# Sums' load, product, output projection, router and the output's first terms of the third layer: five stages made one

### Which function is being tuned?

```python
xn = _layernorm(x, axis=-1)
x = x + _L3_attn_ref(xn, ...) + _L3_ffn_ref(xn, ...)

def _L3_attn_ref(X_embed, Wq, bq, Wk, bk, Wv, bv, Wo, bo):
    ...
    A = jax.nn.softmax(scores, axis=2)
    Out = jnp.einsum('neab,neax->neax', A, V)
    Out = Out.reshape(N, L, H)
    return Out @ Wo + bo

def _L3_ffn_ref(x, Wq, Wkv, Ws, Wo, bo):
    s = jax.nn.sigmoid(x @ Ws)
    vals, idx = jax.lax.top_k(s, TOPK)
    scores = jnp.zeros_like(s).at[bi, ti, idx].set(vals)
    ...
    attn = jax.nn.softmax(jnp.einsum('bhid,bhjd->bhij', q * scale, k), axis=-1)
    out = jnp.einsum('bhij,bhjd->bhid', attn, v)
    proj = jnp.einsum('bhtd,hde->bhte', out, Wo) + bo[None, :, None, :]
    return jnp.einsum('bhte,bth->bte', proj, scores)
```

### What was edited?

`finish_embedding` does the work of the five stages in one block. Ten of the sixteen loads of the sums are issued by SyncE and six by ScalarE. TensorE makes the router's scores first; VectorE makes the choice, then copies the turned scores, then multiplies the sums with `a` chunk by chunk. TensorE projects a chunk together with the biases of the kept heads into the same bank, VectorE adds bank and bias to `x`, and TensorE turns the chunk of `x` into token order, two chunks behind; ScalarE copies it out. The biases enter as one matmul of 512 columns for a chunk, where they were four matmuls of 128 columns. `acc` now lies in the place of `xn`.

```diff
--- before.py
+++ after.py
@@ -839,9 +839,9 @@
             qf = nc.dram_tensor("qf", (NH3 * DH3, T), F32).ap()
             kf = nc.dram_tensor("kf", (NH3 * DH3, T), F32).ap()
             vf = nc.dram_tensor("vf", (NH3, 128, NT, DH3), F32).ap()
-            embed_attention(nc, x, xn, C, W, io, qf, kf, vf)
-            acc = sc.sb("acc", [128, NT, D])
-            routed_attention(nc, x, xn, C, W, qf, kf, vf, acc)
+            acc, s = xn[:, :].rearrange("p (t d) -> p t d", d=D), sc.sb("s", [128, NT, NH3])
+            embed_attention(nc, x, xn, C, W, io, qf, kf, vf, s[:, :, :], acc)
+            dense_attention(nc, qf, kf, vf.rearrange("h p t d -> h p (t d)"), s, W["wo2"], C["ident"], acc)
             store(nc, [(io["out"].rearrange("(t p) d -> p t d", p=128), acc[:, :, :])])
 
 
@@ -2198,7 +2198,7 @@
                 collect(last, LOOP - 1)
 
 
-def embed_attention(nc, x, xn, C, W, io, qf, kf, vf):
+def embed_attention(nc, x, xn, C, W, io, qf, kf, vf, s, acc):
 
     with Scope(nc, "l3a") as sc:
         qd = nc.dram_tensor("q3_parts", (3, 128, T), BF16).ap()
@@ -2216,82 +2216,104 @@
         column_softmax_sums(nc, *(t.rearrange("q (c x) (e t) -> q x c e t", x=HD, t=128) for t in (qd, kd)), r_dram,
                             xn, [W[n] for n in ("FWq", "FWk", "FWv")],
                             [t.rearrange("(j d) t -> d j t", d=128) for t in (qf, kf)] + [vf.rearrange("h p t d -> p t h d")])
-        r = sc.sb("r", [128, T])
-        spread = r_dram.rearrange("e (c t) -> c e t", c=16)
-        load(nc, "load_r", [(r[c * HD:(c + 1) * HD, :].rearrange("x (e t) -> x e t", t=128),
-                             spread[c].unsqueeze(0).to_broadcast([HD, NT, 128])) for c in range(16)])
-        small(nc, "vr", [("dve", lambda e: e.tensor_tensor(a[:, :], a[:, :], r[:, :], ALU.mult))])
-        linear(nc, "l3o", [dict(terms=[(W["Wo"], a)], dst=x, by="dve", bias=W["bo"], add=x)])
-
-
-def route_top3(nc, src, router, tri, s):
-
-    with Scope(nc, "route3") as sc:
+        finish_embedding(nc, x, xn, a, r_dram, s, acc, C, W)
+
+
+def finish_embedding(nc, x, xn, a, r_dram, s, acc, C, W):
+
+
+
+
+    QS, SP_LOADS = NT // 4, 10
+    with Scope(nc, "l3o") as sc:
+        r, sT = sc.sb("r", [128, T]), sc.sb("sT", [NH3, QS, CH])
         sel, rank = sc.sb("sel", [128, NT, NH3]), sc.sb("rank", [128, NT, NH3])
         gt, eq = (sc.sb(n, [128, NT, NH3, NH3]) for n in ("gt", "eq"))
-        ps = sc.ps("ps", [128, NT * NH3])
-        own, logits_ready, scored = sc.sem("dve_step"), sc.sem("logits_ready"), sc.sem("scored")
+        s_ps, y_ps, t_ps = sc.ps("s_ps", [128, 2, CH]), sc.ps("y_ps", [128, 4, CH]), sc.ps("t_ps", [128, 2, CH])
+        r_loaded, logits_ready, s_ready, own = sc.sem("r_loaded"), sc.sem("logits_ready"), sc.sem("s_ready"), sc.sem("dve_step")
+        chosen, turned, turned_sb, scaled = sc.sem("chosen"), sc.sem("turned"), sc.sem("turned_sb"), sc.sem("scaled")
+        projected, x_ready, tokens, copied = sc.sem("projected"), sc.sem("x_ready"), sc.sem("tokens"), sc.sem("copied")
+        spread = r_dram.rearrange("e (c t) -> c e t", c=16)
+
+        def load_r(eng, c):
+            eng.dma_start(r[c * HD:(c + 1) * HD, :].rearrange("x (e t) -> x e t", t=128),
+                          spread[c].unsqueeze(0).to_broadcast([HD, NT, 128])).then_inc(r_loaded, 16)
+
         with nc.Block() as block:
-            @block.tensor
-            def _(pe):
-                router_logits(pe, ps, src, router, NH3).then_inc(logits_ready, 1)
...
-        copied = [sc.sem("copied0"), sc.sem("copied1")]
-        with nc.Block() as block:
+            @block.sync
+            def _(sp):
+                for c in range(SP_LOADS):
+                    load_r(sp, c)
+
             @block.tensor
             def _(pe):
                 def turn(q):
                     if q >= 2:
                         pe.wait_ge(turned_sb, q - 1)
                     for t in range(4):
-                        mm = pe.transpose(s_ps[0:NH3, q % 2, t * 128:(t + 1) * 128], s[:, 4 * q + t, :], ident)
+                        mm = pe.transpose(s_ps[0:NH3, q % 2, t * 128:(t + 1) * 128], s[:, 4 * q + t, :], C["ident"])
                     mm.then_inc(turned, 1)
 
-                turn(0)
-                for q in range(NT // 4):
-                    if q + 1 < NT // 4:
-                        turn(q + 1)
+                def project(q):
+                    if q >= 4:
+                        pe.wait_ge(x_ready, q - 3)
+                    pe.wait_ge(turned_sb, q + 1)
+                    pe.matmul(y_ps[:, q % 4, :], W["bo3"], sT[:, q, :], start=True, stop=False)
+                    pe.wait_ge(scaled, q + 1)
+                    pe.matmul(y_ps[:, q % 4, :], W["Wo"], cols(a, q), start=False, stop=True).then_inc(projected, 1)
+
+                def to_tokens(q):
+                    pe.wait_ge(x_ready, q + 1)
                     if q >= 2:
-                        pe.wait_ge(copied[q % 2], q // 2)
-                    pe.wait_ge(turned_sb, q + 1)
+                        pe.wait_ge(copied, q - 1)
                     for t in range(4):
                         tile = 4 * q + t
-                        pe.matmul(a_ps[:, q % 2, t, :], x[:, tile * 128:(tile + 1) * 128], ident, start=True, stop=False)
-                        mm = pe.matmul(a_ps[:, q % 2, t, :], sT[:, q % 2, t, :], bo, start=False, stop=True)
-                    mm.then_inc(added, 1)
+                        mm = pe.transpose(t_ps[:, q % 2, t * 128:(t + 1) * 128], x[:, tile * 128:(tile + 1) * 128], C["ident"])
+                    mm.then_inc(tokens, 1)
+
+                router_logits(pe, s_ps[:, 0, :], xn, W["Ws"], NH3).then_inc(logits_ready, 1)
+                pe.wait_ge(chosen, 1)
+                for q in range(QS):
+                    turn(q)
+                for q in range(QS):
+                    project(q)
+                    if q >= 2:
+                        to_tokens(q - 2)
+                to_tokens(QS - 2)
+                to_tokens(QS - 1)
+
+            @block.scalar
+            def _(act):
+                for c in range(SP_LOADS, 16):
+                    load_r(act, c)
+                act.wait_ge(logits_ready, 1)
+                act.activation(s.rearrange("p t e -> p (t e)"), s_ps[:, 0, 0:NT * NH3], ACT.Sigmoid).then_inc(s_ready, 1)
+                for q in range(QS):
+                    act.wait_ge(tokens, q + 1)
+                    act.activation(acc[:, 4 * q:4 * q + 4, :].rearrange("p t d -> p (t d)"), t_ps[:, q % 2, :], ACT.Copy).then_inc(copied, 1)
 
             @block.vector
             def _(dve):
-                for q in range(NT // 4):
+                steps = Steps(dve, own)
+
+                def finish(q):
+                    dve.wait_ge(projected, q + 1)
+                    dve.scalar_tensor_tensor(out=cols(x, q), in0=y_ps[:, q % 4, :], scalar=W["bo"], in1=cols(x, q),
+                                             op0=ALU.add, op1=ALU.add).then_inc(x_ready, 1)
+
+                dve.wait_ge(s_ready, 1)
+                top_mask(dve, steps, s, sel[:, :, :], TOP3, NH3, C["tri8"], gt[:, :, :, :], eq[:, :, :, :], rank[:, :, :])
+                dve.tensor_tensor(s, s, sel[:, :, :], ALU.mult).then_inc(chosen, 1)
+                for q in range(QS):
                     dve.wait_ge(turned, q + 1)
+                    dve.tensor_copy(sT[:, q, :], s_ps[0:NH3, q % 2, :]).then_inc(turned_sb, 1)
+                dve.wait_ge(r_loaded, 16 * 16)
+                for q in range(QS):
+                    dve.tensor_tensor(cols(a, q), cols(a, q), cols(r, q), ALU.mult).then_inc(scaled, 1)
                     if q >= 2:
-                        dve.wait_ge(added, q - 1)
-                    dve.tensor_copy(sT[:, q % 2, :, :].rearrange("p t n -> p (t n)"), s_ps[0:NH3, q % 2, :]).then_inc(turned_sb, 1)
-
-            @block.scalar
-            def _(act):
-                for q in range(NT // 4):
-                    act.wait_ge(added, q + 1)
-                    act.activation(acc[:, 4 * q:4 * q + 4, :], a_ps[:, q % 2, :, :], ACT.Copy).then_inc(copied[q % 2], 1)
+                        finish(q - 2)
+                finish(QS - 2)
+                finish(QS - 1)
 
 
 def dense_attention(nc, qd, kd, vd, s, wo2, ident, acc):
@@ -2686,14 +2708,6 @@
                         sp.dma_start(dram, src).then_inc(stored[j % 2], 16)
                 for p in range(2):
                     sp.wait_ge(stored[p], n_stores * (len(jobs) // 2))
-
-
-def routed_attention(nc, x, xn, C, W, qd, kd, vd, acc):
-    with Scope(nc, "l3f") as sc:
-        s = sc.sb("s", [128, NT, NH3])
-        route_top3(nc, xn, W["Ws"], C["tri8"], s[:, :, :])
-        start_output(nc, x, s, W["bo3"], C["ident"], acc)
-        dense_attention(nc, qd, kd, vd.rearrange("h p t d -> h p (t d)"), s, W["wo2"], C["ident"], acc)
 
 
 def store(nc, pairs, name="store"):
```

### What did one profiled run look like?

The page is one execution under the profiler, slowest core; times in us unless marked ns, Lnnn a source line. Parts: engine busy times, 40 slices in busy tenths (PEclk is TensorE's granted clock), DMA queues, the critical chain, the costliest instruction groups (busy, mean ns, idle before and its releaser), DMA issues. The chain is left out here.

```text
span 6567.5 us, 77263 instructions
## 1 busy us (share of the span) xinstructions
PE 4805.5 (73%) x21771; PEld 1638.9 (25%) x21771; DVE 5103.5 (78%) x6384; ACT 4652.0 (71%) x6699; POOL 1908.6 (29%) x1305
## 2 busy tenths in 40 slices
PE   4799987869648868523333468888877599999997
PEld 2233332333212212100000112222222333333333
DVE  5699996343557657398898489999998299999997
ACT  3566664424545535699899589999998188888886
POOL 0277763000020000000000000000000099999998
PEclk7899998879769979755555689999999599999999
DMA  0000000000031121100000232233322211111110
GB/s 19 28 1 0 0 0 19 16 0 0 17 108 38 28 47 36 30 0 0 4 0 0 77 39 40 40 40 41 41 40 38 44 23 38 34 35 33 33 33 13
DMA packets 205406, 176.72 MB, mean 27 GB/s; under 512 B 145522, under 2 KB 186750, under 8 KB 196830
## 3 DMA queue, kind: packets, MB, share of 16 engines
q1 hardware_dynamic: 205038, 172.33, 13.3%
HBM read 121.05 MB, written 51.23 MB: 26 GB/s over the span
## 5 line engine op out<-in xcount | busy, mean ns | idle before, releaser
L2183 DVE TENSOR_REDUCE cs_neg<-cs_s_ps 128x1 f32<-128x1024 f32 x1024 | 1185.4, 1215 | 75.2 <-PE cs_s_ps L2047 51.6
L2101 ACT ACTIVATE cs_E<-cs_s_ps,cs_neg 128x1024 f32<-128x1024 f32 x1024 | 1136.3, 1115 | 78.6 <-DVE cs_neg L2183 70.8
L2529 POOL TENSOR_TENSOR da_psum<-da_psum,da_P 128x1024 f32<-128x1024 f32 x384 | 909.3, 2368 | 66.0 <-POOL da_psum L2529 50.4
L1474 PE MATMUL hypb_o_ps<-hypb_P,hypb_vq 128*32 128x512 f32 (+3 forms) x640 | 194.5, 933 | 607.6 <-DVEq L1865 404.0
L2581 DVE TENSOR_TENSOR da_P<-da_P,da_lift 128x1024 f32<-128x1024 f32 x512 | 604.4, 1212 | 0.5 <-PE da_lift L2412 0.5
L2469 ACT ACTIVATE da_P<-da_P 128x1024 f32<-128x1024 f32 x512 | 533.7, 1057 | 95.0 <-DVE da_P L2581 72.8
L2047 PE MATMUL cs_s_ps<-cs_q,cs_k 64*128 64x512 bf16 x2048 | 401.8, 396 | 268.7 <-ACT cs_E L2101 230.5
L2465 ACT ACTIVATE da_P<-da_s_ps 128x1024 f32<-128x1024 f32 x512 | 522.8, 1024 | 97.3 <-DVE da_run L2556 36.2
L2387 PE MATMUL da_s_ps<-da_q,da_k 64*128 64x512 f32 x2048 | 540.4, 632 | 34.4 <-ACT da_P L2465 18.6
L2058 PE MATMUL cs_r_ps<-cs_E,cs_w 128*32 128x512 f32 x4096 | 552.6, 613 | 2.5 <-POOL cs_w L2143 0.9
L673 POOL TENSOR_TENSOR scan_hC<-scan_h,scan_c_sb 128x512 f32<-128x512 f32 x256 | 400.9, 1586 | 497.8 <-DVE scan_h L710 497.8
(11 more groups left out here) (449 smaller groups left out, 9470.7 us busy)
## 6 DMA issues: line engine op xcount, KB each, us to landing
da_q<-qf SPq DMA_DIRECT2D x32, 512.0 KB, 8.8
da_k<-kf SPq DMA_DIRECT2D x32, 512.0 KB, 10.7
cs_q<-q_parts SPq DMA_DIRECT2D x384, 32.0 KB
cs_k<-k_parts SPq DMA_DIRECT2D x384, 32.0 KB
qf<-cs_side_sb SPq DMA_DIRECT2D x32, 256.0 KB, 3.3
kf<-cs_side_sb SPq DMA_DIRECT2D x32, 256.0 KB, 4.5
vf<-cs_side_sb SPq DMA_DIRECT2D x32, 256.0 KB, 5.2
da_v<-vf SPq DMA_DIRECT2D x16, 512.0 KB, 11.4
```

The costliest lines, as they stand in the source:

```text
L2101: act.activation(E[:, seg.slot(t, E_RING), h, :], s_ps[:, seg.slot(u, RING, 2), :], ACT.Exp, bias=neg[:, g, j, h:h + 1], accum_out=z[:, g, ...
L2183: dve.tensor_reduce(neg[:, g, j, h:h + 1], s_ps[:, seg.slot(u, RING, 2), :], AX.X, ALU.max, negate=True).then_inc(maxed, 1)
L2529: pool.tensor_tensor(psum[:, :, :], psum[:, :, :], P[:, g % RING, :, :], ALU.add).then_inc(pooled, 1)
```

### How fast was the old version?

| | before |
|---|---|
| median of 3 runs | 6571.62 us (6561.44 to 6583.52) |
| the profiled execution's own time | 6569.29 us |
| span in its profile | 6567.5 us |
| TensorE clock granted, mean | 0.859 |
| busy: TensorE, VectorE, ScalarE, GpSimd | 4805.5, 5103.5, 4652.0, 1908.6 us |

### What was predicted before the run?

The prediction took a chain of short stages, one engine at work at a time, as the bound. Load beside router 34, chunks 28 and tail 3 make 65 us in place of 127, 62 less: 6509 us, between 6488 and 6530.

### Did it help?

Faster: a run takes 1.1% less time than it did.

| | before | after |
|---|---|---|
| median (us) | 6573.68 (6561.44 to 6583.52, 4 runs) | 6497.24 (6488.72 to 6521.58, 4 runs) |
| the profiled execution's own time | 6569.29 | 6521.58 |
| span in its profile | 6567.5 | 6519.8 |
| first load of the sums to dense attention's first load | 127.0 | 63.9 |
| from there to the end | 1354.6 | 1354.4 |

The ratio is 0.9891, with a 95% interval from 0.9867 to 0.9914: 76 us less in the median. The timeline of the kernel after answers to the earlier trace rows; ACTq is the queue from which ScalarE issues transfers.

A forecast was written before the change was run, and what follows sets the result against it.

The forecast's parts named there:

- the way to a slower time that was named: Dense attention to the end, 1,355 us, runs 6% longer with buffers and code placed elsewhere, about 6594 us; slower had 0.03.
- Load and router side by side: Block's start: load, at most 34.9 us, beside router scores to chosen heads, 23.7, eight turns, 8, and hand-overs; about 34 us.
- Eight chunks at 3.5 us and 3 us of tail: Rest of the block: eight chunks paced by TensorE, 28 us, then the last chunk's sum, transpose and copy, 3 us.
- the price of a pass of 512 columns: TensorE's chunks: 0.53 us a pass, four passes making 2.1 us a chunk, with the clock at its lower level.
- 62 us less in the end: First load of the sums to dense attention's first load: 65 us in place of 127, all of the saving on the path.

### Why was the prediction right?

The forecast was 6509 us, within 6488 to 6530, and faster; the kernel took 6497.24 us. The main cause is the one that it named: five stages in which one engine worked at a time, 127.0 and 125.7 us in two traces, became one block of 63.9 and 55.3 us, and nothing else could begin before it ended. What follows, dense attention to the end, took 1354.0 to 1356.4 us in all eight traces, so the way to a slower time that was named, a longer dense attention, did not come about.

Two parts carry the gain. The sums' load, 26.8 us from the first issue until all of it had landed, is hidden beside the router: with the router's scores made to wait for it, the stage took 84.1 us where the changed kernel's shortest took 55.3, and the median rose by 30.9 us. And TensorE's last step does less: with the biases and the token order made again by eight matmuls of 128 columns (sixteen passes in the trace) for each chunk, the stage also took 84.1 us and the median rose by 26.6 us.

The second part is passes and clock together. At the same granted clock a chunk with the small matmuls took 4.19 us against 2.55 (upper level), or 7.49 against 4.86 (lower), which is by estimate 13 to 21 of the 28.8 us for eight chunks. The rest is that the chunks with the small matmuls ran at 0.50 for their last 35 us, and the changed kernel's turns and chunks at a mean of 0.94. All four traces with the small matmuls had about 0.50 for most of that step; that the small matmuls bring it about is not shown.

With both taken back the stage took 112.0 us, and the kernel was only 7.2 us faster than before (ratio 0.9988, 0.9978 to 0.9997). Between 112.0 and the 125.7 or 127.0 of the kernel before lie 14 to 15 us of stage for one block and chunks by themselves. The medians, with 2 to 14 us, bear out some of it, and it was not taken apart further.

The sum, step by step:

- Load and router side by side, ending at about 34 us: 33.5 us measured. The choice followed the scores as forecast, the scores took 13.8 us instead of 10.9, and the turns (transposes) of the chosen scores with all hand-overs 6.8 instead of 9 to 10, so the sum came out by two errors that cancel. The scores' price too was one of mixed clocks: before, they had a mean of 0.65 (5135.7 to 5146.6 us), and in the new block, where they came after 4.1 us without a matmul, 0.50:

```profile
5101.00:5116.00 15.00, 13.79 (x64) 13.73 (x64) 0.20 (x1) 1.67 (x2) 0.00 (x0) 0.50 0.53 66
```

  Nothing waited for the load: VectorE's product began right behind its last copy of turned scores.
- Eight chunks at 3.5 us and 3 us of tail, 31 us: 30.4 us measured in the first trace of the changed kernel, but again by cancelling. The step that failed is the price of a pass of 512 columns, 0.53 us, which was put down to the clock's lower level; in the chunks it is about the upper level's. At the granted clock of 0.50 a pass takes 1.03 us and a chunk 4.86; at 0.94 a pass takes 0.56 and a chunk 2.55. The first trace had three chunks at the lower level and a fourth in part; the second had its turns and chunks in one window at 0.94, and its stage was 8.6 us shorter. The row that the price came from was a projection that ran at both levels (a granted clock of 0.54 until 5129 us, 1.00 after), and the mean over it was carried into chunks taken to run at 0.50.
- 62 us less in the end: 63.1 us of stage in the first pair of traces, 71.7 with the changed kernel's shortest stage, and 76 and 72 us in the medians of two series. Of the 10 to 14 us more than forecast, 8.6 are the clock in the turns and chunks. The rest lies within the scatter of the stretch ahead, which ended between 5075.2 and 5101.5 us in traces of kernels that are alike there: the interval of the 76 us reaches from 57 to 87.

The levels are those that the Trainium skill gives in "TensorE: Matmul & The Clock Gate" (What's actually happening), 1.2 and 2.4 GHz; the rows agree, with 1.03 us against 0.56 for the same pass.

One more sum was off: 6% of dense attention's 1,355 us are 81 us, not the 84 that the forecast of 6594 us for the slower way used. Nothing hangs on it.

The load's second queue made the load shorter. Sixteen issues by SyncE spanned 25.53 us, and the load's last packet ended 33.5 us after the first issue (32.5 in the other trace of the kernel before), so that of the 34.9 us before the product only 1.5 lay behind the last packet, with the end of a block in them. Ten issues by SyncE beside six by ScalarE spanned 18.29 us, and the last packet ended 27.8 us after the first issue (26.0 to 29.0 in six traces). The Trainium skill says in "DMA: Bandwidth & Descriptors" (Issuing engines are not separate DMA queues) that issuing from several engines saves only the sequencer's issue time; the trace agrees, with 7.2 us less of issue and 5.7 us less of load. A load by one queue in the new block was not tried. VectorE's product began 33.8 and 34.2 us after the first issue in the changed kernel's two traces, so by estimate a load of 32.5 to 33.5 us would just have been hidden too, and the split may be worth nothing here.

### What carries over to other kernels?

Where short stages follow each other behind barriers, lay two chains side by side that do not need one another; the gain is the shorter chain, here 28.8 us of stage for a load of 26.8, and undoing only that (one added wait) measures it. Beside it, count passes: 512-column matmuls and transposes in place of pairs of 128-column matmuls were worth as much in this case, though by estimate only 13 to 21 us of it by the passes and the rest by the clock. Take a price per matmul only together with the granted clock of its own window, and look at two traces of a kernel before explaining ten microseconds.

### What did the runs show of the hardware?

TensorE kept the lower clock through 50 us of unbroken work: in both traces of the kernel before it was busy 51.9 of 53 and 51.7 of 52 us with passes of 128 columns, at a granted clock of 0.50. In the block with those passes put back the clock was 0.99 for 13 us and then fell to 0.50 with no idle time in that first window (13.00 us busy of 13.00). And the same code ran its chunks at 0.50 for 16 us on end in one execution (16.00 us busy of 16.00), while in another its turns and chunks together had a mean of 0.94. Of the six traces of the new block that one alone has no such fall in its chunks (1.00 from 5108 to 5129 us); what decides it stays open.
